# 118 extra matmuls on a tile of zeros, at five places of TensorE's program

## The diff under test

A tile `zeros` (128 x 512 bf16) is filled by VectorE as its first instruction. A new step, `warm n after`, makes TensorE run n matmuls of 512 columns on it, into OA, with start and stop set. The first step, 30 of them, comes ahead of `prep 0`; 8 come ahead of `k 0`; 28 ahead of the first `rows`; 20 ahead of the first `scores`; 32 ahead of the second layer's first `rows`. `after` is the semaphore that says that OA is empty: v_ready for 1, x3 for 2. TensorE already waited for ld_const ahead of its first step, and the new step stands behind that wait.

```diff
 STEPS = """
-stat1 0, norm1 0, stat1 1, prep 0, ...
+warm 30 0, stat1 0, norm1 0, stat1 1, prep 0, ...
-... turn1 1, k 0, load pqc 0,
+... turn1 1, warm 8 0, k 0, load pqc 0,
-q 1, prep 2, v 0, v 1, fold_p 0, rows 0 0, rows 0 1, ...
+q 1, prep 2, v 0, v 1, fold_p 0, warm 28 1, rows 0 0, rows 0 1, ...
-rows 1 2, rows 1 3, scores 0 0, rows 2 0, ...
+rows 1 2, rows 1 3, warm 20 1, scores 0 0, rows 2 0, ...
-fc2 1 1, rows 8 0, ...
+fc2 1 1, warm 32 2, rows 8 0, ...
...
+        zeros = sb("zeros", [P, N], BF16)
...
+            e.memset(zeros, 0.0).then_inc(zeroed, 1)
             e.memset(onesb, 1.0).then_inc(ones_ready, 1)
...
             e.wait_ge(ld_const, 16)
             for step, *i in ORDER:
-                if step == "prep":
+                if step == "warm":
+                    n, after = i
+                    e.wait_ge(zeroed, 1)
+                    if after == 1:
+                        e.wait_ge(v_ready, 1)
+                    elif after == 2:
+                        e.wait_ge(x3, BEFORE[1])
+                    for _ in range(n):
+                        mm(OA[:, :], zeros[:, 0:P], zeros)
+                elif step == "prep":
                     prep(i[0])
```

More of the change, by code:

```diff
@@ L160 @@
 STEPS = """
-stat1 0, norm1 0, stat1 1, prep 0, norm1 1, load x 0, turn1 0, load cols 0, load const 0, load mod_a 0, load x 1,
-load qk 0, load v 0, load rows 0, load mod_b 0, load ones 0, load context 0, load kv 0, turn1 1, k 0, load pqc 0,
+warm 30 0, stat1 0, norm1 0, stat1 1, prep 0, norm1 1, load x 0, turn1 0, load cols 0, load const 0, load mod_a 0, load x 1,
+load qk 0, load v 0, load rows 0, load mod_b 0, load ones 0, load context 0, load kv 0, turn1 1, warm 8 0, k 0, load pqc 0,
 load mod_a 1, k_parts 0, q 0, q_parts 0, prep 1, k 1, load mod_b 1, load rows 1, fold_b 0, add_p 0, add_p 1, k_parts 1,
-q 1, prep 2, v 0, v 1, fold_p 0, rows 0 0, rows 0 1, rows 0 2, q_parts 1, rows 0 3, rows 1 0, max_row 0, rows 1 1,
-rows 1 2, rows 1 3, scores 0 0, rows 2 0, rows 2 1, scores 0 1, rows 2 2, scores 0 2, load kv 1, load mlp 0, max_row 1,
+q 1, prep 2, v 0, v 1, fold_p 0, warm 28 1, rows 0 0, rows 0 1, rows 0 2, q_parts 1, rows 0 3, rows 1 0, max_row 0, rows 1 1,
+rows 1 2, rows 1 3, warm 20 1, scores 0 0, rows 2 0, rows 2 1, scores 0 1, rows 2 2, scores 0 2, load kv 1, load mlp 0, max_row 1,
 rows 2 3, scores 0 3, load qk 1, values 0 0, load v 1, rows 3 0, values 0 1, values 0 2, prep 3, fold2 0 0, fold2 0 1,
@@ L182 @@
 fc1 1 0, fc1 1 1, fc1 1 2, fc1 1 3, norm1 2, fc1 1 4, turn1 2, k 2, k_parts 2, q 2, fc1 1 5, fc1 1 6, fc1 1 7, fc2 1 0,
-fc2 1 1, rows 8 0, rows 8 1, rows 8 2, q_parts 2, rows 8 3, stat1 3, v 2, max_row 8, rows 9 0, norm1 3, rows 9 1,
+fc2 1 1, warm 32 2, rows 8 0, rows 8 1, rows 8 2, q_parts 2, rows 8 3, stat1 3, v 2, max_row 8, rows 9 0, norm1 3, rows 9 1,
 load mlp 1, rows 9 2, turn1 3, scores 8 0, rows 9 3, rows 10 0, k 3, rows 10 1, rows 10 2, max_row 9, values 8 0,
@@ L300, in build @@
         ld_ctx, fill_k, st_out = sem("ld_ctx"), sem("fill_k"), sem("st_out")
-        c_dve, c_pool = sem("c_dve"), sem("c_pool")
+        c_dve, c_pool, zeroed = sem("c_dve"), sem("c_pool"), sem("zeroed")
         consts, filled, ones_ready, silu = sem("consts"), sem("filled"), sem("ones_ready"), sem("silu")
```

## What the kernel has to compute

```python
mod = silu(t_emb) @ ada_w + ada_b                 # shift, scale, gate, twice
qkv = (ln(x) * (1 + scale_sa) + shift_sa) @ qkv_w + qkv_b
attn = softmax(einsum('bnhd,bmhd->bhnm', q, k) * SCALE)
x = x + gate_sa * (einsum('bhnm,bmhd->bnhd', attn, v) @ sa_proj_w + sa_proj_b)
x = x + cross_attention(ln(x), context) @ ca_proj_w + ca_proj_b
h = gelu((ln(x) * (1 + scale_ff) + shift_ff) @ fc1_w + fc1_b)
x = x + gate_ff * (h @ fc2_w + fc2_b)
```

## Baseline

| what | value |
|---|---|
| measured time, 3 runs | median 289.4 us (285.87 to 290.8) |
| profiled execution, slowest core (core 0) | span 288.5 us |
| TensorE busy | 240.1 us, 83% |
| VectorE, ScalarE, GpSimd busy | 159.2, 107.3, 67.5 us |
| mean granted TensorE clock, core 0 | 0.917 |
| const used by VectorE for the first time (identb) | at 6.12 us |
| chain that ended last, TensorE's share | 44% |

### Its profile

How to read it: one execution, slowest core, us unless ns; L and a number is a source line. 1 busy time by engine, 2 the same in 40 slices (tenths; PEclk the granted TensorE clock), 3 DMA queues, 4 the chain that set the end, 5 groups by cost and what they waited for, 6 DMA issues and landing times.

```text
span 288.5 us, 4562 instructions; the slowest of 8 cores (280.3 to 288.5 us)
## 1 busy us (share of the span) xinstructions
PE 240.1 (83%) x1694; PEld 148.9 (52%) x1694; DVE 159.2 (55%) x325; ACT 107.3 (37%) x220; POOL 67.5 (23%) x142
## 2 busy tenths in 40 slices
PE   0689956499989999998889979818979989685996
PEld 0635611234444663546537768705757666443884
DVE  2422798354588878465175543107845885488310
ACT  2010102143567565664544034000633747243331
POOL 2205931034211121003200122202305761402100
PEclk9997985557799999999999999987979999999799
DMA  6999999921300000000000003970890000000000
GB/s 114 247 287 245 204 255 200 315 95 43 113 2 3 1 3 1 2 0 3 1 0 0 0 2 48 104 66 1 252 155 1 4 3 5 0 0 3 0 18 18
DMA packets 12987, 20.33 MB, mean 70 GB/s; under 512 B 1493, under 2 KB 10405, under 8 KB 12197
## 3 DMA queue, kind: packets, MB, share of 16 engines
q1 hardware_dynamic: 12965, 20.04, 31.9%
HBM read 14.12 MB, written 0.26 MB: 50 GB/s over the span
## 4 chain that ended last, share of the span: by engine, by line
PE 44%; DVE 11%; DMA 5%; issue 3%; ACT 3%; POOL 3%; SPq 1%; POOLq 0%; DVEq 0%; ACTq 0%
PE PB L962 12%; PE A L962 10%; PE R L962 9%; PE OA L962 8%; DMA qst<-qpart 3%; PE MI L1142 2%; DVE cmax L822 2%; DMA qst<-mrow 2%; DVE wide L823 2%; DVE stat L637 1%; DVE tok L648 1%; DVE cqt L839 1%; DVE x L763 1%; POOL rstd L507 1%; DVE nmax L721 1%
## 5 line engine op out<-in xcount | busy, mean ns | idle before, releaser
L721 DVE TENSOR_REDUCE nmax<-R 128x1 f32<-128x512 f32 (+1 forms) x96 | 62.1, 685 | 26.9 <-PE R L962 26.0
L909 ACT ACTIVATE ring<-A 128x512 f32<-128x512 f32 x96 | 52.1, 596 | 39.0 <-PE A L962 36.3
L962 PE MATMUL R<-kst,qst 96*128 96x512 bf16 (+1 forms) x128 | 39.1, 390 | 12.3 <-DMA qst<-qpart 8.5
L962 PE MATMUL A<-qst,kst 99*128 99x256 bf16 (+1 forms) x256 | 33.5, 265 | 6.7 <-DMA qst<-mrow 6.5
L962 PE MATMUL OA<-ring,vaug 128*32 128x256 f32 (+1 forms) x512 | 32.0, 353 | 0.3 <-ACT u L916 0.3
L962 PEld LDWEIGHTS A<-qst,kst 99*128 99x128 bf16 x256 | 21.1, 104 | 18.3 <-DMA qst<-mrow 7.4
L962 PEld LDWEIGHTS R<-kst,qst 96*128 96x128 bf16 x128 | 11.0, 104 | 31.1 <-DVE nmax L721 15.3
L506 POOL TENSOR_SCALAR rstd<-mv 128x2 f32<-128x2 f32 (+1 forms) x12 | 2.3, 191 | 83.7 <-DVE mv L640 83.6
L557 POOL TENSOR_SCALAR mpart<-nmax 128x8 bf16<-128x8 f32 x16 | 3.2, 200 | 78.4 <-DVE nmax L721 57.0
L901 ACT CAST mrow<-MI 12x256 bf16<-12x256 f32 (+1 forms) x16 | 4.8, 299 | 41.4 <-PE MI L962 41.3
L962 PEld LDWEIGHTS OA<-ring,vaug 128*32 128x32 f32 x512 | 12.7, 113 | 10.9 <-issue 6.8
(11 more groups left out here) (176 smaller groups left out, 393.2 us busy)
## 6 DMA issues: line engine op xcount, KB each, us to landing
w<-in_w SPq DMA_DIRECT2D x4, 1024.0 KB, 10.7
kst<-kpart SPq DMA_DIRECT2D x24, 128.0 KB, 5.9
qst<-qpart SPq DMA_DIRECT2D x18, 128.0 KB, 9.3
ada_b<-in_ada_b SPq DMA_DIRECT2D x2, 1024.0 KB, 14.1
w_pqc<-in_pqc SPq DMA_DIRECT2D x2, 768.0 KB, 11.6
rowv<-in_rowv SPq DMA_DIRECT2D x2, 640.0 KB, 12.5
ada_a<-in_ada_a SPq DMA_DIRECT2D x2, 512.0 KB, 12.4
w_qk<-in_qk SPq DMA_DIRECT2D x2, 512.0 KB, 6.9
```

The costliest lines, as they stand in the source:

```text
L721: e.tensor_reduce(to, r, AX.X, ALU.max, negate=True).then_inc(s_max, 1)
L909: e.activation(ring[:, m % RING, :], A[:, m % 2, :], ACT.Exp).then_inc(exp_done, 1)
L962: return e.matmul(o, l, r, start=start, stop=stop, skip_group_check=True)
```

## Timing with the edit

Run time went up by 1.6%.

The changed kernel is slower, by less than 2%: the ratio to the kernel before is 1.0156, with a 95% interval of 1.012 to 1.0192. The executions behind the ratio took 291.2 to 293.9 us.

What follows compares the result with a forecast made beforehand. Where the change acts, TensorE's speed was taken to be set by waits on DMA, then by its own clock. About 0 at the start, +7, -7.5 and -1 us gave about -1.5 us: 288 us, range 281 to 296.

Steps and rivals of the forecast that it cites:

- -1 us in the second layer: Ahead of the second layer's first rows: 32 matmuls, 6.7 us, fit into the idle 7.09 us; next few run faster, -1 us.
- Cost of one matmul, 0.21 us at full clock: Each further 512-column matmul on TensorE was claimed to cost about 0.21 us at full clock.
- +7 us at the first rows and scores: Ahead of first rows, 28 matmuls cost +5.9 us; ahead of first scores, 20 add 1 to 4 us if the clock falls.
- -7.5 us behind them: From first scores at 53.77 us to clock recovery near 78 us: 24 us shrink to 16.7 us, -7.5 us.
- the prediction's own ratio of 29 to 42: Matmuls done in 60 to 65 us: 29 at granted clock 0.50, against 42 in the same time at 1.00.
- The way to a slower end that the prediction named: Clock falls again behind the added matmuls; their 6 to 10 us are paid, nothing comes back: 297 us.
- 0 at the start: At the start, 30 matmuls delay by some 3 to 5 us; DMA-paced stages and faster projections give it back: about 0.

## Looking back

### Why the prediction was wrong

The prediction was a small gain: 288 us, by a sum of 0 for the start, +7 us for the matmuls ahead of the first rows and scores, -7.5 us for faster matmuls behind them, and -1 us in the second layer. Measured was a loss: ratio 1.0156 (1.012 to 1.0192), 5.1 us on the median core. The delay ahead of the first scores came as forecast, and only about half of the expected gain came behind it. The executions behind that ratio, 291.2 to 293.9 us, lie within the range of 281 to 296 us, but on the other side of 289.4 us.

**Main cause.** The 28 matmuls ahead of the first rows are put where TensorE does not wait. They need the bank that VectorE empties, which was free at about 38 us, just when the rows were ready; they take 6.2 us, and most of it delays the rows: these start at 43.6 us on the median core, against 37.4 us with the same start but without the matmuls ahead of rows and scores, and at 41.9 us against 37.6 us in the pair without the added matmuls at the start. The speed they keep up is gone before it is of use: the rows behind them leave TensorE idle for part of each 0.60 us of VectorE's maximum, and at 46 to 51 us the clock fell to half again. With the 20 ahead of the first scores alone, the ratio was 0.9986 (0.9938 to 1.0034) and the median core took 282.4 us; with the 28 added, 1.0119 (1.0031 to 1.0206) and 285.9 us. That is 3.5 of the 5.1 us; the second kernel's figures rest on two executions. By the medians of the 8 cores in one trace of each kernel, the changed one was 8.2 us late at the first scores, 4.4 us at the first turned output, 4.7 us at the second layer's first rows and 2.7 us at the end. The kernel before was itself about 2 us late at the start of its trace, so that the loss there looks smaller than 5.1 us.

**Cost of one matmul, 0.21 us at full clock: right.** The 28 took 6.20 us.

**+7 us at the first rows and scores: right.** The first scores came 8.2 us later in the changed kernel and 6.1 us later with these 48 matmuls alone; against the kernel with the same start but without the 48 it was 7.5 us. That the 28 had no wait to hide in, and that the 20 would run partly at half clock (6.1 us, not 4.2 us), was forecast.

**-7.5 us behind them: the step that failed.** The stretch from the first scores to the first turned output went from 21.8 to 18.0 us on the median core: -3.8 us, half of it. Two things were wrong in that term. It counted 24 us as if all were at half clock, though in 65 to 70 us the clock before was already 0.84: by the granted clock of the slowest core, 18.7 of the 24 us were at half, for which the prediction's own ratio of 29 to 42 would give about 5.8 us (an estimate). And it took for granted that the clock would stay up. It fell again on all 8 cores, behind 16 one-column matmuls (the second layer's modulation) in the middle of the attention. With those moved ahead of the added 20, the second fall was gone on all 8 cores and the stretch took 13.8 us. Of the 4.2 us that this is shorter, 1.95 us is the moved work itself; the fall had cost the other 2.3 us. They do not bring the fall each time: with the 20 alone, or with the 28 and 20, the clock stayed up on 6 of 16 cores with these matmuls in place, and there the stretch took 15.6 us, against 16.8 to 18.7 us on the others. That the clock is what gives time back, and not the delay, is shown by 28 and 20 matmuls on one row and one column of the array: they held the first scores back by 13 us, the clock stayed at 0.50 behind them, and the stretch took 21.2 us, as before (21.8 us).

The way to a slower end that the prediction named, the clock falling again with little coming back, is in part what happened.

**0 at the start: probably 1 to 2 us too low.** It was expected that stages paced by DMA would take up the late first modulation (14.2 us instead of 8.6 us) and that faster projections would give it back. Most of it came back: the first projection's 8 matmuls took 3.60 us instead of 6.34 us. The projection of the values started at 30.1 to 30.7 us in four kernels with the old start and at 31.7 to 33.4 us in three with the new one; but the kernel before itself was at 32.9 us in its one trace, so the 1 to 2 us are not certain. The time of the start by itself was not settled: the kernel with the start and the second layer's matmuls alone gave one usable time, 290.2 us.

**-1 us in the second layer: right in kind, about twice as large.** The 32 took 7.07 us in a wait of as much: from the last matmul of the MLP to the next rows it was 7.0 us before and 6.7 us after, on the median core. From those rows to the end it took 90.5 us before and 88.5 us after. The three kernels with the 32 took 88.3 to 88.6 us for it, the five without 89.7 to 91.1 us, so the gain is about 2 us. The clock in that place, from 190 to 200 us on the slowest core, was 0.69 and 0.62 before and 1.00 after.

The Trainium skill (TensorE: Matmul & The Clock Gate, What's actually happening) says that the throttled clock is the default and that activity lifts it. The trace agrees: with the 20 alone the clock went from 0.50 to 1.00 as they ran.

### What to carry to other kernels

In this case matmuls that only keep the clock up paid where TensorE waited anyway (32 of them in a wait of 7 us brought about 2 us), and cost where it did not (28 of them, 6.2 us). Look up in the timeline what releases the next real instruction, and at what time the added ones can start, for a semaphore that they need may come just when the real work is ready. Ask also what runs between them and the stage that is to be faster; in this case the clock fell again behind the rows that VectorE paces, and on most cores behind one-column matmuls. Moving the work that lets the clock fall can do more than adding work: in this case moving 16 one-column matmuls alone into a wait took the median core from 282.1 to 280.3 us (ratio 0.9899, 0.9792 to 1.0006, so not quite sure). In the changed kernel the same move won nothing (287.8 us against 287.2 us): the 16 took 3.41 us at half clock ahead of the added 20, and that delayed the first scores by as much as the later stretch won.

### What the hardware showed that was not expected

The clock stayed low while TensorE was busy. With matmuls of one row and one column TensorE was busy for 5.00 of 5.00 us from 60 to 65 us on core 5, at a clock of 0.50, while 20 matmuls on the whole array, all zeros, raised it from 0.50 to 1.00. During the 28 of one row and one column the clock even fell from 1.00 to 0.50, on all 8 cores. Core 4, on which they ran from 38.10 to 46.06 us:

```profile
40.00:42.00 2.00, 2.00 (x11) 0.73 (x10) 0.00 (x0) 0.00 (x0) 0.00 (x0) 1.00 1.12 212
42.00:44.00 2.00, 2.00 (x7) 0.62 (x6) 0.00 (x0) 0.00 (x0) 0.00 (x0) 0.59 1.13 180
44.00:46.00 2.00, 2.00 (x6) 0.38 (x5) 0.00 (x0) 0.00 (x0) 0.00 (x0) 0.50 0.84 185
```

The Trainium skill (TensorE: Matmul & The Clock Gate, What's actually happening) says that the gate is set by how busy the engine has been of late; this run differs, if busy is read as the profile's busy time, and the measurement decides.

The granted clock at the start of a trace is not to be trusted. Stretches of the changed kernel, core 4:

```profile
7.00:10.00 3.00, 3.00 (x8) 1.07 (x9) 1.69 (x7) 0.00 (x0) 0.91 (x2) 1.00 0.98 278
10.00:13.00 3.00, 3.00 (x15) 1.29 (x14) 1.10 (x5) 0.00 (x0) 0.44 (x2) 1.00 1.01 293
```

Both show 1.00, but 8 equal matmuls fit into the first 3 us and 15 into the second: the first ran at about half the speed. Before the change, too, the first 16 one-column matmuls took 3.55 us, and they take 1.84 us behind the added ones. The first projection tells the same, on core 0 before and core 4 after:

```profile
15.89 6.34 PE L962 MATMUL R<-xt,w_qk 128*128 128x512 f32 x8 [0.73 <-ACT xt L873]
```

```profile
20.31 3.60 PE L964 MATMUL R<-xt,w_qk 128*128 128x512 f32 x8
```

The first entry that the trace holds for the clock is a rise to 1.00, at 17.9 to 21.3 us on the 8 cores before and at 9.1 to 11.9 us after; ahead of it the views show 1.00 without an entry. So the mean clocks of 0.917 and 0.959 are both too high, and they do not show that the changed kernel reached the full clock about 10 us sooner at its start.
